# Attention over 32 batches in two layers: the group stages of all groups but the first moved one step forward against the batches

## What was changed

`group_at` tells at which step an engine does a stage of a group. The stages of the first group of a layer stay at their step; those of every other group come one step (LEAD) sooner, in both layers and on every engine. The load of the context of group g (from the third on) is issued one step sooner too. The lags of the batches stay.

```diff
+    LEAD = 1
...
         def group_at(step, after):
-            g = (step - after) // GB
-            return NG * layer + g if (step - after) % GB == 0 and 0 <= g < NG else None
+            at = step - after
+            if at == 0:
+                return NG * layer
+            g = (at + LEAD) // GB
+            return NG * layer + g if (at + LEAD) % GB == 0 and 1 <= g < NG else None
...
-                    if step == (0 if g < 2 else GB * (g - 1)):
+                    if step == (0 if g < 2 else GB * (g - 1) - LEAD):
```

## What the kernel has to compute

```python
x = x + _L0_xattn_ref(_layernorm(x), ctx, w_q, w_kv, w_o)          # 16 heads of 8, one shared key/value head, band of 32
x = x + _L0_ffn_ref(_layernorm(x), ...)                            # one shared and 8 routed experts, ternary weights
x = x + _L1_xattn_ref(_layernorm(x), ctx, ctx, Wq, bq, Wk, bk, Wv, bv, Wo, bo)   # 16 full heads
x = x + _L1_ffn_ref(_layernorm(x), ...)                            # ternary weights, depthwise convolution

# inside an attention, for each of the 32 batches:
q, k, v = x_norm @ Wq, ctx @ Wk, ctx @ Wv
out = softmax(q @ k.T * scale) @ v @ Wo
```

## Where the time went without the edit

| what | before |
|---|---|
| time, median of 3 runs | 754.85 us (752.87 to 755.06) |
| the profiled execution: its time / its span | 754.75 us / 753.0 us |
| busy: PE, DVE, ACT, POOL | 570.6, 439.5, 404.0, 302.8 us |
| mean granted TensorE clock | 0.885 |
| layer 0 attention, first score matmul to the last of the by-query ones | 31.5 to 205 us |
| layer 1 attention, the same | 411.5 to 584 us |

### Its profile

How to read it: one execution, slowest core, us unless ns; L and a number is a source line. 1 busy time by engine, 2 the same in 40 slices (tenths; PEclk the granted TensorE clock), 3 DMA queues, 4 the chain that set the end, 5 groups by cost and what they waited for, 6 DMA issues and landing times. The chain is left out here.

```text
span 753.0 us, 15782 instructions
## 1 busy us (share of the span) xinstructions
PE 570.6 (76%) x5646; PEld 370.7 (49%) x5646; DVE 439.5 (58%) x1173; ACT 404.0 (54%) x857; POOL 302.8 (40%) x524
## 2 busy tenths in 40 slices
PE   3478999887988968376421598888889819999995
PEld 1234555544547824264311377766777714444442
DVE  5266866565525555178461667778766355656653
ACT  2025656565668624277530166656565713777776
POOL 8311105997008067367484412342200062454421
PEclk9999999999985589579655789999999959999996
DMA  6874422322000011512216444444340000000001
GB/s 166 167 188 77 76 47 35 46 31 34 3 2 1 0 42 53 157 29 58 64 41 76 60 53 62 60 72 52 46 50 3 3 0 1 0 29 15 15 15 43
DMA packets 46765, 37.16 MB, mean 49 GB/s; under 512 B 5984, under 2 KB 44128, under 8 KB 46688
## 3 DMA queue, kind: packets, MB, share of 16 engines
q1 hardware_dynamic: 42016, 31.54, 23.4%
q0 software_dynamic: 2048, 4.20, 2.4%
q10 hardware_dynamic: 2624, 0.41, 0.4%
HBM read 13.32 MB, written 9.44 MB: 30 GB/s over the span
## 5 line engine op out<-in xcount | busy, mean ns | idle before, releaser
L640 DVE TENSOR_REDUCE a_nmax<-bank 128x4 f32<-128x384 f32 (+1 forms) x256 | 152.6, 617 | 112.7 <-PE bank L780 62.8
L534 ACT ACTIVATE a_prob<-bank 128x512 f32<-128x512 f32 x256 | 148.2, 598 | 98.2 <-PE bank L800 50.6
L1633 PE MATMUL bank<-c_taps,c_xp 128*128 128x512 f32 x192 | 92.3, 618 | 5.5 <-ACT c_xp L1611 5.5
L824 PE MATMUL bank<-a_prob,a_vs 128*32 128x128 f32 (+1 forms) x1536 | 71.6, 320 | 0.9 <-ACT a_o_t L534 0.6
L302 POOL TENSOR_TENSOR a_mean<-a_bn 128x4 f32<-128x4 f32 x16 | 3.3, 204 | 165.9 <-DVE a_bn L288 165.4
L783 PE MATMUL bank<-a_ks,qs 127*128 127x128 f16 x512 | 45.6, 227 | 23.6 <-issue 12.7
L1633 PEld LDWEIGHTS bank<-c_taps,c_xp 128*128 128x128 f32 x192 | 35.5, 196 | 41.5 <-issue 33.7
L780 PE MATMUL bank<-a_ks,qs 127*64 127x96 f16 x1024 | 38.5, 221 | 19.6 <-issue 14.5
L824 PEld LDWEIGHTS bank<-a_prob,a_vs 128*32 128x32 f32 x1536 | 40.8, 112 | 24.6 <-issue 15.4
L1542 DVE SCALAR_TENSOR_TENSOR c_hid<-c_th,bank 128x512 f32<-128x512 f32 x32 | 22.0, 687 | 52.0 <-ACT c_th L1618 51.9
L783 PEld LDWEIGHTS bank<-a_ks,qs 127*128 127x128 f16 x512 | 33.0, 101 | 32.7 <-DVE a_nmax L640 17.8
(11 more groups left out here) (241 smaller groups left out, 1273.0 us busy)
## 6 DMA issues: line engine op xcount, KB each, us to landing
qs<-a_hi SPq DMA_DIRECT2D x32, 128.0 KB
qs<-a_lo SPq DMA_DIRECT2D x32, 128.0 KB
h_sorted<-a_empty SPq DMA_DIRECT2D x5, 512.0 KB, 10.2
e_h_in<-h_sorted SPq DMA_DIRECT2D x10, 256.0 KB, 5.4
y_sorted<-e_y SPq DMA_DIRECT2D x10, 256.0 KB, 2.3
x_res<-in_x SPq DMA_DIRECT2D x8, 256.0 KB, 5.6
a_ctx_tok<-in_ctx SPq DMA_DIRECT2D x8, 256.0 KB, 8.9
a_ks<-a_hi SPq DMA_DIRECT2D x16, 128.0 KB
```

Source lines behind the costliest of these rows:

```text
L534: return f.activation(out, in_, func, **more)
L640: v.tensor_reduce(nmax[t % 2][:, 4 * u:4 * u + 4], src, AX.X, ALU.max, negate=True).then_inc(maxed, 1)
L824: last = mm.matmul(weighted_out[VM * u:VM * u + VM, S * i:S * i + WIDE], values[:, pv % GB, h if layer == 1 else c, :], probs[:, h:h + WID ...
L1633: mm.matmul(tile, xp[g % 2][:, t % GB, k:k + S], taps[:, k, :], start=k == 0, stop=False)
```

## Timing with the edit

Run time went down by 3.4%.

| what | before | after |
|---|---|---|
| time, median of 4 runs each | 754.95 us (752.87 to 757.4) | 729.95 us (728.35 to 730.33) |
| ratio, with its 95% interval | | 0.9664 (0.9631 to 0.9696) |
| the profiled execution: its time / its span | 754.75 / 753.0 us | 730.33 / 728.6 us |
| busy: PE, DVE, ACT, POOL | 570.6, 439.5, 404.0, 302.8 us | 563.1, 440.5, 404.7, 303.4 us |
| mean granted TensorE clock | 0.885 | 0.881 |

The kernel became 25.0 us faster. The instructions are the same, 15782 of them, and the busy times of DVE, ACT and POOL stay within about 1 us; PE's fell by 7.5 us and the rest is idle time. The lines of the kernel are four further on in the file: L784 is the L780 of before, L787 is L783, L828 is L824, L889 is L885.

The account below looks back on a forecast made before the run. Layer 0 attention's steady steps were taken as set by TensorE and engines handing it tiles, stopping every four batches. 754.85 - 13.5 - 3 + 0.9 + 3.2 - 3 = 739.5 us, between 733 and 748.

Parts of the forecast that it names:

- the copies are what is waited for, and a step hides them: Layer 0 attention: TensorE's 14.5 us of "issue" waits are for query-copy DMAs; one step sooner gives them 4 to 5 us more.
- the rival: Query copies are limited by transfers sharing the DMA queues; waits stay, later starts add 4 us: 759 us; chance of slower 0.03.
- 13.5 us of waits: Layer 0 attention: of 14.5 us of TensorE waits before new groups' scores, all go except about 1 us of group 1.
- 3 us of slow matmuls behind them: Layer 0 attention: matmuls run slow after a wait (12 in 1.51 us, before it 16 in 1.07); 3 us back.
- 0.9 us lost at its start: Start of layer 0: group 1's norm statistics now stand ahead of group 0's lower query half, plus 0.9 us.
- that of group 1 was put at 1 us: Layer 0, group 1: about 1 us of wait stays, as its copies queue behind the weight loads.
- the later start of layer 1: Start of layer 1: group 1's expert-output add and statistics move ahead of the last key-tile clear, plus 3.2 us.
- the gain of layer 1 as one group's: Layer 1 attention: only group 1 coming a step sooner was counted, estimated at minus 3 us.

## Review

### Why the prediction was right in its mechanism and wrong in its size

**The main cause.** Once in four batches TensorE waited for four DMAs that copy the projected queries into the stacked tile. In layer 0, 11.3 to 11.9 us passed from their issue to the first matmul that read them, while TensorE had run out of other work 9.6 to 10.0 us after the issue in the middle of the layer (groups 2 to 6) and 7.2 us after it at the last group. The change gave them one step more. Two measurements carry this: with copies of half the size and no stage moved the kernel took 729.92 us against 754.85 before (the change itself took 729.95); and with the norm, the turning of x, the query projection and its copies alone one step sooner it took 732.86 us. With the context's stages alone sooner it took 750.01 us.

**How far that goes.** The copies explain layer 0 and most of layer 1. Half copies alone took 13.7 us off the stretch between first and last maxima of layer 0, where the change took 12.9, and 7.4 us off that of layer 1, where the change took 11.8. Of the other 4.4 us about 2.2 are what half copies left of the last group's wait, and 1.9 are in the interval before it, which no wait for the copies explains. Nor is every wait that goes a gain: with the context's stages alone sooner the waits for no visible reason in layer 0 fell from 14.5 to 4.4 us, waits of 8.8 us for the norm came in their place, and that layer did not become shorter (171.2 us, 169.4 before).

**Right: the copies are what is waited for, and a step hides them.** The prediction took a wait that the profile puts down to nothing ("issue") for a DMA wait. Six of the seven waits of layer 0 are gone, and the rival, copies limited by other transfers on the queues and not by their start, fell.

**Layer 0: the sum right by luck.** The terms for layer 0 were 13.5 us of waits, 3 us of slow matmuls behind them and 0.9 us lost at its start, 15.6 us in all. With the lead in layer 0 alone the kernel gained 15.4 us. But in the changed kernel the waits shrank by 10.5 us (14.5 to 4.0), not 13.5: that of group 1 was put at 1 us and came to 4.05. Its copies are issued only 1.5 us sooner (39.14 us, 40.64 before), behind the loads of the expert weights in SyncE's order, while TensorE reaches them 2.3 us sooner. Of the six waits that went, the one of 1.46 us before group 6 gave nothing, as a wait of 2.0 us for the norm took its place (the four steps around it took 23.60 us and take 23.52). What made up for it was in no term: the first wait of the layer shrank by 2.2 us (3.25 to 1.02), since the query projection of group 1 (2.07 us) now runs in it, and a wait of 1.7 us for the context went. The 0.9 us for the start came nearly as forecast: the query copies of group 0 are issued 0.8 us later (20.83 us, 20.05 before). With the lead in layer 0 alone, that layer's stretch from first to last maxima is 13.7 us shorter; 2.3 us more appear between the two layers, 1.9 of them up to the end of the issues that store the experts' output, which no run here explains; and the same stretch of layer 1, which that kernel leaves as it was, took 2.6 us longer in the profiled execution.

**The slow matmuls behind a wait: right in kind, about twice too large.** The prediction put 3 us on matmuls that are slow behind the waits of layer 0. They do take longer behind the longest wait, where the granted clock falls. The stretches of the kernel before ahead of, during and behind the wait of 4.38 us:

```profile
178.00:182.90 4.90, 4.90 (x68) 3.17 (x68) 3.49 (x9) 3.39 (x9) 4.73 (x4) 1.00 0.58 63
183.00:187.30 4.30, 0.00 (x0) 0.00 (x0) 0.00 (x0) 0.26 (x2) 1.30 (x1) 1.00 0.32 33
187.40:188.90 1.50, 1.50 (x22) 0.60 (x26) 1.05 (x4) 0.38 (x1) 0.00 (x0) 0.63 0.00 0
188.90:190.70 1.80, 1.80 (x17) 0.53 (x18) 0.63 (x2) 0.80 (x2) 0.00 (x0) 0.50 0.01 2
190.70:193.00 2.30, 2.30 (x31) 1.58 (x29) 1.02 (x2) 1.61 (x4) 0.00 (x0) 0.89 0.00 0
193.00:197.00 4.00, 4.00 (x62) 2.50 (x62) 2.01 (x6) 2.60 (x9) 0.00 (x0) 1.00 0.03 5
```

(Columns: stretch, its length, busy us and instructions of PE, PEld, DVE, ACT, POOL, then the granted clock, the DMA share and GB/s.) The clock is 0.63 and 0.50 behind the wait, that is mostly the lower level of 1.2 GHz, and 1.00 again in the last stretch. The four steps around this wait took 22.93 us and take 16.94 now: 6.0 us for a wait of 4.38, so 1.6 us came from the clock. Half copies bear this out: there the wait was 1.84 us, the clock 1.00 behind it, and the same four steps took 18.85 us, 1.9 more than without a wait. The waits before groups 2 to 5 show no such cost: they were 6.4 us together, and their intervals became 6.2 us shorter. So 1.6 us stand against the 3 that were put down. The Trainium skill, "TensorE: Matmul & The Clock Gate", section "What's actually happening", says that a clock gate sets the array to 1.2 or 2.4 GHz by how busy it has been; the rows above agree, with 0.50 for the lower level.

**Right: the later start of layer 1.** Adding the expert output of group 1 and its statistics ahead of the last clear was put at 3.2 us. With the lead in layer 1 alone the stretch between the layers grew by 3.3 us, and with the lead in both layers the time from the clear before the last one to the first scores grew by 3.4 us.

**Wrong: the gain of layer 1 as one group's, "which I estimate at minus 3 us".** This is the step that failed. The prediction counted the sooner start of group 1 alone, put every other group of layer 1 at nothing, and so, with the later start of 3.2 us, netted the layer to nearly nothing; the attention of layer 1 gained 11.8 us between its first and last maxima, and the kernel 9.4 us with the lead in layer 1 alone. The waits for the copies were there in layer 1 too: 5.85 us at its start, 2.56 us at group 1 and 3.93 us at the last group, with the clock at 0.52 and 0.51 for 3.5 us behind it. The first is no gain: it shrank to 2.94 us, but the scores behind it start later. The last group alone gave 5.9 us (22.63 to 16.75 for its four steps). Group 1, the one that was counted, gave 2.4 us (23.71 to 21.28), not far from the 3. The four intervals in the middle gave 1.3 us together: there the copies, 11.0 to 11.2 us from issue to use, had come just in time before, with at most 0.33 us of wait. The sixth interval gave 2.1 us (22.18 to 20.06). That last figure is no wait for the copies: TensorE had none there before, and with half copies in both kernels the interval shrinks as much (21.97 to 20.06). An explanation that no run here tests: at the end of the layer one step's worth of group work drops out of the interval, and at the beginning the same work falls into steps in which no scores run yet.

Counting layer 1 at its measured 9.4 us of gain in place of a loss of 0.2 (3 less 3.2) turns 739.5 into about 730 us, the time that was measured. The agreement is that close because the errors in layer 0 cancel.

**The range.** Its lower end, 733 us, allowed 6.5 us for terms that were too small. The missing gain of layer 1, 9.6 us, was larger than that. The prediction quotes no wait of layer 1, and its estimate of 3 us there rests on no row.

### What to carry to other kernels

Where a wait for no visible reason stands at the same place of every group, take the time from the issue of its DMAs to the end of the wait, and compare it with the shortest run of steps that the schedule gives them: here the last group, with nothing to do for a group after it, had the shortest steps and the longest wait (4.38 us, 1.2 to 2.3 for the others of layer 0). List such waits in every layer that shares the code before summing. A wait that goes is worth its length only if no other ends at nearly the same time. Moving work ahead also moves it onto the start of the pipeline: here 3.2 us of VectorE work, put ahead of a clear, made layer 1 start 3.3 us later.

### What the runs showed of the hardware that was not expected

At the last group of layer 0, four query copies of 128 KB, each to 8 partitions, took 11.6 us from the first issue to use, and four of 64 KB to 4 partitions took 9.1 us: half the bytes saved 2.5 us. In layer 1 it was 10.9 and 8.8 us. Over the 11.6 us the DMA engines were busy 40% of the time on average and moved 47 GB/s, so the engines as a whole were not full.

The Trainium skill, "SBUF — State Buffer", section "Door 1: The DMA port swizzle", says that a transfer's rate depends on how many SBUF ports its partitions reach, with 27.2 GB/s as the limit of one; 8 partitions in a row reach two ports and 4 reach one. An estimate from that page gives 2.4 us for each copy of either size, 9.6 us for four one after another. The full copies fit with about 2 us on top; the half copies, at 9.1 us, took less than the estimate, and the measurement decides: in this kernel fewer bytes to fewer partitions landed sooner. The sum takes the four copies one after another, which no trace here shows; they go to different partitions.
